# Second attention: row tiles visited two at a time; first attention: one copy moved ahead of an exponent

**Trace summary.** The page is one execution under the profiler, slowest core; times in us unless marked ns, Lnnn a source line. Parts: engine busy times, 40 slices in busy tenths (PEclk is TensorE's granted clock), DMA queues, the critical chain, the costliest instruction groups (busy, mean ns, idle before and its releaser), DMA issues. The chain is left out here.

```text
span 831.2 us, 16470 instructions
## 1 busy us (share of the span) xinstructions
PE 766.5 (92%) x6160; PEld 566.6 (68%) x6160; DVE 566.0 (68%) x976; ACT 362.1 (44%) x710; POOL 317.6 (38%) x246
## 2 busy tenths in 40 slices
PE   5899999999979898789999999999999999999995
PEld 2677777777855456657767777677677677677682
DVE  4797779777933765874864854955946846847756
ACT  6656575656524223353353343343433533533321
POOL 2754655456522313452533433423423513522110
PEclk8999999999999999899999999999999999999997
DMA  8422201221029000210310310401302101100002
GB/s 292 174 87 76 76 25 50 76 76 50 27 59 224 19 32 21 69 59 1 103 51 1 107 44 2 150 0 34 118 0 81 70 0 50 50 0 27 1 1 103
DMA packets 35411, 51.65 MB, mean 62 GB/s; under 512 B 5675, under 2 KB 17963, under 8 KB 35379
## 3 DMA queue, kind: packets, MB, share of 16 engines
q1 hardware_dynamic: 35235, 50.93, 19.0%
q10 hardware_dynamic: 144, 0.29, 0.1%
HBM read 40.73 MB, written 10.49 MB: 62 GB/s over the span
## 5 line engine op out<-in xcount | busy, mean ns | idle before, releaser
L1245 POOL TENSOR_TENSOR g_qsw<-g_qsw,att_sinq 128x512 f32<-128x512 f32 x64 | 82.5, 1293 | 191.6 <-ACT g_qsw L1163 191.6
L87 PE MATMUL att_a_ps<-att_xTh,att_wql 128*128 128x512 f32 x256 | 107.2, 419 | 16.0 <-DVE g_qcos L1294 11.3
L1163 ACT ACTIVATE g_qsw<-att_a_ps 64x512 f32<-64x512 f32 x128 | 75.8, 592 | 99.1 <-PE att_a_ps L87 82.0
L1294 DVE TENSOR_TENSOR g_qcos<-att_a_ps,att_cosq 128x512 f32<-128x512 f32 x64 | 44.1, 690 | 87.5 <-ACT g_qsw L1163 87.4
L87 PE MATMUL att_a_ps<-att_xTl,att_wqh 128*128 128x512 f32 x256 | 100.8, 394 | 0.0
L87 PE MATMUL att_a_ps<-att_xTh,att_wqh 128*128 128x512 f32 x256 | 100.7, 394 | 0.0
L87 PE MATMUL att_a_ps<-g_woh,g_ol 128*128 128x512 f32 x224 | 90.6, 404 | 0.0
L87 PE MATMUL att_a_ps<-g_woh,g_oh 128*128 128x512 f32 x224 | 88.7, 396 | 0.0
L87 PE MATMUL att_a_ps<-g_wol,g_oh 128*128 128x512 f32 x224 | 88.3, 394 | 0.0
L1181 ACT ACTIVATE g_oh<-g_o_ps 128x256 fp32r<-128x256 f32 x128 | 42.1, 381 | 98.0 <-PE g_o_ps L1469 97.7
L1352 DVE SCALAR_TENSOR_TENSOR all_x_all<-att_a_ps,all_small,all_x_all 128x512 f32<-128x512 f32 x64 | 47.9, 749 | 50.9 <-PE att_a_ps L87 50.8
(11 more groups left out here) (185 smaller groups left out, 1636.1 us busy)
## 6 DMA issues: line engine op xcount, KB each, us to landing
att_wq_land<-in_wq SPq DMA_DIRECT2D x8, 1024.0 KB, 6.8
att_wo_land<-in_wo SPq DMA_DIRECT2D x8, 1024.0 KB, 5.3
k_scratch<-a_krot SPq DMA_DIRECT2D x8, 512.0 KB, 2.6
v_scratch<-a_vrow SPq DMA_DIRECT2D x8, 512.0 KB, 3.6
att_kT<-k_scratch SPq DMA_DIRECT2D x8, 512.0 KB, 5.0
att_vr<-v_scratch SPq DMA_DIRECT2D x8, 512.0 KB, 3.4
a_ctx_t<-in_ctx SPq DMA_DIRECT2D x8, 256.0 KB, 3.7
a_land<-in_wk SPq DMA_DIRECT2D x8, 256.0 KB, 3.8
```

The costliest lines, as they stand in the source:

```text
L87: last = pe.matmul(out, w, m, start=(k == 0 and n == 0), stop=(k == k_steps - 1 and n == 2))
L1163: act.activation(qsw[h:h + 64, i % 2], bank("q", i, first)[64 - h:128 - h, :], ACT.Copy)\
L1245: pool.tensor_tensor(t, t, sinq[:].rearrange("p (o q) -> p o q", o=1).broadcast_to([P, D // SEQ, SEQ]), ALU.mult).then_inc(s["qsin"], 1)
L1294: dve.tensor_tensor(qcos[:, i % 2].rearrange(per_seq, q=SEQ), bank("q", i, first)[:].rearrange(per_seq, q=SEQ), cosq[:].rearrange("p (o q) ...
```

**Starting point.**

| what | value |
|---|---|
| median of 3 runs | 834.94 us |
| profiled execution | 833.03 us |
| its span | 831.2 us, 16470 instructions |
| PE busy / PEld busy | 766.5 us (92%) / 566.6 us (68%) |
| DVE busy | 566.0 us (68%) |
| ACT busy | 362.1 us (44%) |
| POOL busy | 317.6 us (38%) |
| mean granted TensorE clock | 0.979 of full speed |

**Reference program.**

```python
# first attention: channels 64, tokens 512, 8 heads of 8 channels, window of 16
k_win, v_win = k[:, :, idx], v[:, :, idx]
dots = jnp.einsum('bhdt,bhdtw->bhtw', qh, k_win) * scale
attn = jax.nn.softmax(dots, axis=-1)
x = x + jnp.tanh(g_xattn[0]) * _pointwise(Wo, bo, einsum('bhtw,bhdtw->bhdt', attn, v_win))
...
# second attention: 32 query heads in 8 groups that share one key/value head of 128 channels
q, k = _rope((query @ wq) heads), _rope((key @ wk) heads)
scores = jnp.einsum('bhgqd,bhkd->bhgqk', qg, k) / scale
masked = jnp.where(mask[:, None, None].astype(bool), scores, -1000000000.0)
w = jax.nn.softmax(masked, axis=-1)
out = jnp.einsum('bhgqk,bhkd->bhgqd', w, v)
x = x + jnp.tanh(g_xattn[1]) * (out @ wo)
```

**Change tried.** In the first attention ScalarE copies the transposed values of a tile (`keep_values(p, 0)`) before the exponent of its first half, and not after it. In the second attention the loop over row tiles goes in steps of two for all groups but the last: both tiles' weights times values, then two transposes, two query projections, two output projections. Each of the two PSUM tiles `o_ps` holds two row tiles (a whole bank of 2 KB), and one instruction of ScalarE and one of VectorE takes both row tiles where two did; the use of the `a_ps` banks is reordered to match. The last group keeps its loop. The diff, cut:

```diff
-                exp(p, 0)
                 keep_values(p, 0)
+                exp(p, 0)
...
-        o_ps = [al.ps(f"o_ps{b}", [P, GH, SEQ]) for b in range(2)]
+        o_ps = [al.ps(f"o_ps{b}", [P, 2, GH, SEQ]) for b in range(2)]
...
-        for t in range(PAIRS + 1):
-            order += [("q", t + AHEAD)] * (t + AHEAD < QT) + [("out", t - 1)] * (t > 0)
+        for u in range(0, PAIRS, 2):
+            order += [("q", i) for i in (u + AHEAD, u + AHEAD + 1) if i < QT] + [("out", u), ("out", u + 1)]
...  # ScalarE
+                def two_high(u):
+                    act.wait_ge(s["av"], PAIRS * g + u + 2)
+                    after(act, s["wo"], PAIRS * g + u)
+                    for b in range(2):
+                        act.activation(oh[:, :, :, b], o_ps[b][:], ACT.Copy).then_inc(s["ohi"], 2)
...
+                for u in range(0, PAIRS if q else 0, 2):
+                    two_high(u)
+                    if u + 2 < PAIRS:
+                        transposed(u + 2)
+                        transposed(u + 3)
+                    for i in range(u + AHEAD, min(u + AHEAD + 2, QT)):
+                        swap(g + 1, i)
...  # VectorE
+                def two_low(u):
+                    for b in range(2):
+                        dve.wait_ge(s["ohi"], 2 * (PAIRS * g + u) + 2 * b + 2)
+                        dve.tensor_tensor(ol[:, :, :, b], o_ps[b][:], oh[:, :, :, b].bitcast(F32),
+                                          ALU.subtract).then_inc(s["olo"], 2)
...
+                for u in range(0, PAIRS if q else 0, 2):
+                    two_low(u)
+                    for i in range(u + AHEAD, min(u + AHEAD + 2, QT + 1)):
+                        rotate(g + 1, i - 1)
+                        if i < QT:
+                            cosine(g + 1, i)
+                    if u not in LATE:
+                        add(g, u)
+                        add(g, u + 1)
...  # TensorE
                 def attend(t):
-                    pe.wait_ge(s["pt"], PAIRS * g + t + 1)
-                    after(pe, s["olo"], 2 * (PAIRS * g + t))
+                    if not q or t % 2 == 0:
+                        pe.wait_ge(s["pt"], PAIRS * g + t + (2 if q else 1))
+                        after(pe, s["olo"], 2 * (PAIRS * g + t))
...
-                for t in range(PAIRS):
-                    attend(t)
-                    if t + 2 < PAIRS:
-                        transpose(t + 2)
-                    if q and t + AHEAD < QT:
-                        project_q(g + 1, t + AHEAD)
-                    if t and (t - 1 not in LATE or not q):
-                        project_out(g, t - 1, parts=parts)
+                for u in range(0, PAIRS if q else 0, 2):
+                    attend(u)
+                    attend(u + 1)
+                    if u + 2 < PAIRS:
+                        transpose(u + 2)
+                        transpose(u + 3)
+                    for i in range(u + AHEAD, min(u + AHEAD + 2, QT)):
+                        project_q(g + 1, i)
+                    if u not in LATE:
+                        project_out(g, u)
+                        project_out(g, u + 1)
```

More of the change, by code:

```diff
@@ L339, in body @@
                     keep_turned(p - 1, 1)
+                keep_values(p, 0)
                 exp(p, 0)
-                keep_values(p, 0)
                 swap_k(p, 0)
@@ L1180, in out_high @@
                     for b in range(2):
-                        act.activation(oh[:, t % 2, :, b], o_ps[b][:], ACT.Copy).then_inc(s["ohi"], 1)
+                        act.activation(oh[:, t % 2, :, b], o_ps[b][:, t % 2], ACT.Copy).then_inc(s["ohi"], 1)
+                def two_high(u):
[3 more added lines that the diff above has]
+                        act.activation(oh[:, :, :, b], o_ps[b][:], ACT.Copy).then_inc(s["ohi"], 2)
                 def transposed(t):
@@ L1208, in group @@
                     wo_high(g, woh)
-                for t in range(PAIRS):
-                    if q or t:
-                        out_high(t)
-                    if t + 2 < PAIRS:
-                        transposed(t + 2)
-                    if q and t + AHEAD < QT:
-                        swap(g + 1, t + AHEAD)
-                    if t + AHEAD == QT and q:
-                        act.wait_ge(s["q"], QT * (g + 2))
+                for u in range(0, PAIRS if q else 0, 2):
[5 more added lines that the diff above has]
+                        swap(g + 1, i)
+                    if u + AHEAD + 1 == QT:
                         if wq:
@@ L1221, in group @@
                             wo_high(g + 1, wqh)
-                    if not q and t >= 3:
+                for t in range(0 if q else PAIRS):
+                    if t:
+                        out_high(t)
+                    if t + 2 < PAIRS:
+                        transposed(t + 2)
+                    if t >= 3:
                         experts.copy(act, xt_ps, t - 3)
@@ L1345, in out_low @@
                         dve.wait_ge(s["ohi"], 2 * (PAIRS * g + t) + b + 1)
-                        dve.tensor_tensor(ol[:, t % 2, :, b], o_ps[b][:], oh[:, t % 2, :, b].bitcast(F32),
+                        dve.tensor_tensor(ol[:, t % 2, :, b], o_ps[b][:, t % 2], oh[:, t % 2, :, b].bitcast(F32),
                                           ALU.subtract).then_inc(s["olo"], 1)
+                def two_low(u):
[3 more added lines that the diff above has]
+                                          ALU.subtract).then_inc(s["olo"], 2)
                 def add(g, t):
@@ L1383, in group @@
                         rotate(g + 1, i)
-                for t in range(PAIRS):
-                    if q or t > 1:
-                        out_low(t)
[L1387 to L1392, removed]
-                    if t and (t - 1 not in LATE or not q):
+                for u in range(0, PAIRS if q else 0, 2):
[7 more added lines that the diff above has]
+                        add(g, u + 1)
+                for t in range(0 if q else PAIRS):
+                    if t > 1:
+                        out_low(t)
+                    experts.keep(dve, m_ps, t - 5)
+                    if t:
                         add(g, t - 1)
-                    if not q and t:
                         experts.moments(dve, x_all, s["x"], PAIRS * g, t - 1)
@@ L1464, in attend @@
                 def attend(t):
-                    pe.wait_ge(s["pt"], PAIRS * g + t + 1)
-                    after(pe, s["olo"], 2 * (PAIRS * g + t))
+                    if not q or t % 2 == 0:
+                        pe.wait_ge(s["pt"], PAIRS * g + t + (2 if q else 1))
+                        after(pe, s["olo"], 2 * (PAIRS * g + t))
                     for b in range(2):
                         r = slice(b * SEQ, b * SEQ + SEQ)
-                        last = pe.matmul(o_ps[b][:].rearrange("p h q -> p (h q)"), vr[r, t, :], PT[r, t, :],
+                        last = pe.matmul(o_ps[b][:, t % 2].rearrange("p h q -> p (h q)"), vr[r, t, :], PT[r, t, :],
                                          start=True, stop=True)
@@ L1478, in project_out @@
                     wait_bank(g, kind, t, q)
-                    pe.wait_ge(s["olo"], 2 * (PAIRS * g + t) + 2)
+                    pe.wait_ge(s["olo"], 2 * (PAIRS * g + (t + 1 - t % 2 if q or kind == "late" else t)) + 2)
                     three_passes(pe, bank("out", t)[:], lambda h: (oh[:, t % 2, h].rearrange("p b q -> p (b q)"),
```

**Predicted.** The prediction took the tensor engine to set the time in both attentions. Its terms, -3 us (first attention), -10 us and +6 us (second attention), summed to -7 us, so 828.0 us, range 823 to 833.5 us.

**Outcome.** Run time went down by 0.9%.

| | before | after |
|---|---|---|
| median | 834.83 us (6 runs, 833.88 to 835.38) | 826.63 us (6 runs, 824.68 to 830.03) |
| ratio | | 0.991, 95% interval 0.9888 to 0.9932 |
| profiled execution, its span | 833.03 us, 831.2 us | 826.87 us, 825.0 us |
| mean granted TensorE clock in it | 0.979 | 0.974 |

The kernel is 8.2 us faster. The runs of the changed kernel lie 5.3 us apart, those of the kernel before 1.5 us. The narrow spread is not a property of the kernel before: beside the last experiments 13 more runs of it lay 4.2 us apart (832.2 to 836.4).

What follows compares the result with a forecast made beforehand.

Steps and rivals of the forecast that it cites:

- What bounds the kernel: Both attentions: the tensor engine sets the time, idling only a few microseconds in either stage.
- 7 waits of 0.4 us: First attention: copied before the long exponent, the transposed values come in time; gain 7 x 0.4, about 3 us.
- VectorE and GpSimd have slack: First attention: exponent runs about 0.6 us later, but VectorE and GpSimd behind it have about a microsecond of slack.
- 28 joined visits of two row tiles save 0.35 us each: Second attention: four visits fewer in each of seven groups, fewer changes of matmul kind; gain about 10 us.
- starts 0.9 us late: Second attention, group's end: VectorE takes two tiles before limiting scores, so its chain begins later; 7 x 0.9, about 6 us lost.
- No new waits in the loop: Second attention, elsewhere in the loop: two query projections of 2.8 us cover the splitting, so no new waits expected.
- Sum -7 us: Whole kernel: -3 - 10 + 6 = -7 us, so 828 us.
- the three terms: First attention's waits -3 us, second attention's fewer visits -10 us, its delay at each group's end +6 us.

Runs made afterwards that it cites:

- the last experiments: Second group of four LoRA matmuls moved before the last transposes at the first attention's end: changed kernel 821.37 us, kernel before 831.90 us.

**Why the prediction was right.**

The changed kernel is 8.2 us faster (834.83 to 826.63 us). The main cause is the tensor engine's order in the second attention: with row tiles visited in twos it changes less often between kinds of matmul, and each joined visit saves 0.41 us (two tiles 12.70 us against 13.11). The kernel with this part alone took 828.8 us, 6.2 us less than before. The second cause is the copy moved ahead of the exponent in the first attention, 5.1 us by itself. That the two together gave 8.2 us and not 11.3 is at the edge of the noise and not explained. What the traces do show is that in the profiled execution of the changed kernel 4.0 us of the gain were lost again at the end of the first attention, 3.0 us of them by the granted clock.

Point by point:

- **What bounds the kernel: the tensor engine, in both stages.** Right. With the same order of matmuls but twice as many, narrower copies on ScalarE and VectorE a group took 58.52 us instead of 58.46, so those engines' busy time does not count.
- **First attention: 7 waits of 0.4 us of the tensor engine for ScalarE's copy of the transposed values go away, about 3 us.** Right mechanism, sized too small. The waits vanished, but each tile gained 0.63 us, 4.4 us for seven (the seven output copies span 158.0 us where they took 161.8, over six tiles). The wait as listed, 0.44 us, leaves out what surrounds it: before, the two projection matmuls on either side of it started 0.84 us apart, where matmuls that follow each other without a wait start 0.23 us apart.
- **VectorE and GpSimd have slack for the exponent that now comes after the copy.** Right for the tiles inside the loop, wrong for the last one. There the tensor engine ends up waiting for GpSimd's division anyway: it waited 0.6 and 2.75 us where it had waited 2.46 us, 1.0 us lost, with the same two waits in all four profiles of the new order in which nothing was moved there. The prediction did not look at the stage's end.
- **28 joined visits of two row tiles save 0.35 us each, about 10 us.** Close; 0.41 us, 11.5 us. In the first group none of it showed (62.30 us against 62.03): a wait of 1.8 us for GpSimd's low part of the output weights came in, and the granted clock was 0.75 for some 5 us behind it.
- **At the end of each of seven groups VectorE takes two tiles' outputs before it can limit the next scores, and starts 0.9 us late, about 6 us lost.** Right mechanism, sized too large: 0.63 us each, 4.4 us. ScalarE's wider copy let VectorE begin 0.3 us later, and its two subtractions took 1.29 us where they took 0.76, not 2 x 0.69 = 1.38, as they overlap; but a pause of 0.15 us that VectorE had before the limit took up a part. It does lie on the path: with the last two tiles of each group visited singly again, the scores' wait for VectorE's limit fell from 0.79 to 0.17 us and the kernel took 823.1 us.
- **No new waits in the loop.** Right for the groups inside, wrong for the first one (the 1.8 us above).
- **Sum -7 us.** With the measured sizes it would be -4.4 - 11.5 + 4.4 = -11.5 us: each of the three terms was about 1.5 us too unfavourable to the change. What was overlooked took 5.2 us back in the profiled execution, 3.95 us at the end of the first attention and 1.3 us in the first group, which leaves 6.3 us, about the 6.2 us by which the two profiles differ. So the fit of the total is in part luck: the errors cancelled. The 2 us by which the medians differ more than the profiles are not located.

What took the most back is the clock. In the profile of the changed kernel it went to 1.2 GHz behind the longer wait for the division, and the work of 3.9 us that followed took 6.9 us. With four matmul pairs moved into that wait, so that 1.0 us of it was left, the clock stayed at 2.4 GHz and the kernel took 821.4 us, 5.3 us less (4.9 us by the ratios to the kernel before). The same edit to the kernel before, in whose profile the clock had not fallen there, brought 1.9 us. In the profiles the edit shortened the end of the first attention by 3.7 us in the changed kernel and by 0.8 us in the kernel before. Not all of the rest is its merit: behind an unchanged wait of 1.68 us at about 314 us of the span the clock fell in five of the eight profiles and stayed full in three, that of this edit among them, which is worth 1.6 to 1.8 us. What is not settled is what decides whether the clock falls in one execution: of six profiles with a wait of 2.5 to 2.75 us there, it fell in four, among them one with the old order and its wait of 2.46 us, and in the two with 0.7 and 1.0 us it did not. That the longer wait makes the fall more frequent (three of four profiles, against one of two with the old wait) is not shown by so few. The spread of the runs does not decide it either: the kernel before with that work moved, where the wait is only 0.7 us, had runs 4.4 us apart.

**What to carry to other kernels.**

Where the tensor engine is busy nearly all the time, look at the start-to-start times around each change between kinds of matmul: small matmuls (another shape or precision) between streams of large ones cost more than their busy time, and joining two such visits paid 0.41 us each time. Check what the joining delays at the end of the loop, where the joined results feed the next chain: there single visits were better. And when a stage gets faster, look at its last wait, which now grows; work moved into it is worth up to its own time (here 0.8 of 1.8 us, as another wait then showed) and may keep the clock up.

**What the hardware showed that was not expected.**

- A wait that is listed as 0.44 us cost 0.63 us of the tensor engine's time.
- The granted clock fell to half behind a wait of 2.46 us in one execution and stayed full behind the same wait in another, and likewise for 2.75 us; the transposes behind it took 1.96, 2.75, 3.30 or 3.68 us. It did the same behind a wait of 1.68 us in code that no edit touched, where the full clock saved 1.6 to 1.8 us.
- One 128x512 instruction in place of two of 128x256, on ScalarE and VectorE both, was worth only 0.06 us a group.
